# A graph-attention edge pass: half of each group's sums half a group later, and PSUM banks cleared by ScalarE

## The chip, the cores and the metric

The kernel runs on one core of one Trainium2 chip. The metric is the device time of one execution in microseconds (us). Three runs of the kernel before took 6020.36 us in the median (5996.07 to 6022.79).

## The reference

A graph neural network of two attention layers over 6,250 nodes and 100,000 edges sorted by destination, each layer with a feed-forward net, and then a feed-forward net for the half of the nodes with the largest gate:

```python
for l in range(2):
    xn = layernorm(h)                         # 6250 x 256, 8 heads of 32
    q, k, v = xn @ wq, xn @ wk, xn @ wv
    scores = sum_d(q[dst] * k[src]) * scale   # one per edge and head
    m = segment_max(scores, dst)
    ex = exp(scores - m[dst])
    z = segment_sum(ex, dst)
    agg = segment_sum(ex / z[dst] * v[src], dst)
    h = h + agg @ wo
    h = h + gelu(layernorm(h) @ w1) @ w2
```

Every edge thus needs q of its destination, k and v of its source, and sums over all edges that share a destination.

## The kernel before, in words

A planning phase sorts the work into steps; a node pass computes q, k and v; then for each of two layers an edge pass, a merge of partial sums and a node pass follow; a selection ends the program. The change is in the edge pass and in the planning's tables for it.

A **step** is 128 consecutive edges against one block of 128 destination nodes. There are 832 steps a layer, in 104 **groups** of 8 (`G`), or four **pairs** of steps. The current step's block only stays or rises by one. Each engine runs the same loop over groups, four groups to an iteration, so that tiles with two or four buffers have fixed places (`turn` is buffer, iteration and place). The order inside a group is written out by hand in `WEAVE`; each engine's program walks that list and picks out what it does. Engines wait for each other by counters (`dve_p`, `act_p`, `pe_p`: `wait` and `tick`).

What happens to a group:

- SyncE (`load_idx`, `load_rel`, `load_rest`, `load_flags`, `store_ends`) loads indices, relative destinations, tables and flags two to four groups ahead, one queue in program order. `load_rest` loads four tables (`tab`, `regs_q`, `regs_s`, `regs_a`) into one of four slots when VectorE has scaled the last values and ScalarE has copied the last end sums of the group that held the slot.
- GpSimd gathers rows of k and v by an indirect DMA per step (L652) into `kv`, which has four lanes; it waits for TensorE's end sums of the lane's last group.
- VectorE makes a one-hot matrix from `rel` (`spread`, L676). TensorE multiplies it with `qc` to lay q out per edge (`spread_q`, L780, "q"), two steps a pair, into two PSUM buffers, two pairs ahead of their use. VectorE multiplies k by it (L694, "product") and reduces to scores (L701, "score").
- TensorE transposes the scores (L803). VectorE runs two segmented maximum scans along the edges (L716 "up", L723 "top"), TensorE transposes the maxima back (L812), VectorE subtracts (L728) and stores them (L729), and ScalarE takes exp (L874).
- For each pair ("tail" 0 to 3) VectorE makes a selection matrix (L737) and scales the values by exp (L743); TensorE then adds selection times values into a PSUM bank (L825, "sums"), and ScalarE copies the bank of the block before into `acc` (L887), for each step whether or not the block has changed. After tail 1 and tail 3 TensorE also computes sums for the first and last destination of each step ("ends", L836), which ScalarE copies (L893).

There are four PSUM banks for the sums (`psa`, `SUMS = 4`); block b uses bank b mod 4. Sums are added with `start=False`. Before the sums of a step, TensorE runs a matmul of zeros of 2 columns with `start=True` into the bank of block b + 1 (L823), after which the first sums written there replace what was in it:

```python
for j in (2 * m, 2 * m + 1):
    here, ahead = place[2 * (j % 2)], place[2 * (j % 2) + 1]
    t.matmul(psa[:, bass.ds(ahead, 2)], zeros[:, :], zeros[:, 0:2], start=True, stop=True, ...)
    pe_p.tick(t.matmul(psa[:, bass.ds(here, QC)], sel[:, j, :], kv[:, turn[0], j, D:ROW],
                       start=False, stop=True, ...), turn, f"sums{j}")
```

The banks and columns come from registers, which TensorE and ScalarE load from `regs_q`, `regs_s` and `regs_a` (`values_of`, L468). Before a pair's sums TensorE waits until ScalarE has copied for both steps of the pair before.

All four tails of group g - 1 stand in the body of group g. TensorE's queue in a body is: q of pair 2, maxima transposed, q of pair 3, tail 0, tail 1 with ends, q of pair 0 of the next group, tail 2, q of pair 1 of the next group, tail 3 with ends, scores transposed.

Of the kernel before, what the change touches and what calls it, by code (L numbers as in the profile page):

```python
# [23 lines left out]
P = 128  # L24
# [121 lines left out]
def plan_steps(nc, src, dst, dram, keep):  # L146

    with Phase(nc) as ctx:
# [32 lines left out]
        regs_s = sb("regs_s", [P, SC, 2], I32)  # L181
        regs_a = sb("regs_a", [P, SC, 2], I32)
# [60 lines left out]
        def _(dve):  # L243
# [33 lines left out]
            for ahead, place in ((0, regs_s[:, :, 0]), (1, regs_s[:, :, 1]), (SUMS - 1, regs_a[:, :, 0])):  # L277
# [81 lines left out]
        def _(sp):  # L359
# [15 lines left out]
            sp.dma_start(dram["regs_s"].rearrange("(c p) w -> p c w", p=P), regs_s[:, :, :]).then_inc(s_store, 16)  # L375
# [36 lines left out]
def constants(nc, keep):  # L412

    with Phase(nc) as ctx:
# [17 lines left out]
        def _(dve):  # L432
# [40 lines left out]
def edge_pass(nc, layer, dram, keep):  # L473

    with Phase(nc) as ctx:
# [19 lines left out]
        zeros = sb("zeros", [P, P], BF16)  # L495
# [44 lines left out]
        def groups_of(eng, body):  # L540

            body((0, None, 0), first=True)
            body((1, None, 0))
            body((2, None, 0))
            body((3, None, 0))
            with eng.Fori(0, GROUPS // 4 - 2) as k:
                for r in range(4):
                    body((r, k, 1))
            for g in range(GROUPS - 4, GROUPS):
                body((g % 4, None, g // 4), end=g == GROUPS - 1)  # L550

# [9 lines left out]
        def _(sp):  # L561
# [15 lines left out]
            def load_rest(turn, wait=True):  # L577
                if wait:
# [6 lines left out]
                sp.dma_start(regs_q[:, slot, :],  # L585
                             dram["regs_q"].rearrange("(o s) -> o s", o=1)[:, bass.ds(number(turn, G), G)])\
                    .then_inc(s, 16)
                for regs, name in ((regs_s, "regs_s"), (regs_a, "regs_a")):
                    sp.dma_start(regs[:, slot, :],
                                 dram[name].rearrange("(o s) w -> o (s w)", o=1)[:, bass.ds(number(turn, 2 * G), 2 * G)])\  # L590
                        .then_inc(s, 16)
# [73 lines left out]
        def _(dve):  # L665
            v = nc.vector
            v.memset(zeros[:, :], 0.0).then_inc(s_clear, 1)
            v.memset(psa[:, :], 0.0).then_inc(s_clear, 1)
# [16 lines left out]
            def body(turn, first=False, end=False):  # L685
                before = None if first else later(turn, -1)
                for what, m in WEAVE:
                    lane = turn[0] % 2
# [1170 lines left out]
```

## Time and profile before

| | |
|---|---|
| median of 3 runs | 6020.36 us (5996.07 to 6022.79) |
| profiled execution | 6036.41 us, span 6034.7 us |
| mean granted TensorE clock | 0.863 of full speed |
| TensorE busy (matmul) | 4451.0 us, 74% |
| VectorE busy | 3755.0 us, 62% |
| GpSimd busy | 1716.0 us, 28% |
| ScalarE busy | 1525.7 us, 25% |

Busy times are of one execution. Matmuls are pipelined and their ends are modelled, so TensorE's busy time says less than its starts. An instruction's idle time is that of its engine just before it, with the work whose end released it; "issue" is time in which it waited for nothing that the profile shows, "remote" a wait whose releaser the profile does not find.

### The profile page before, as it was taken

How to read it: one execution, taken by the hardware profiler on the slowest of the kernel's cores; microseconds unless marked ns; L12 is line 12 of the kernel's file. 1: busy time of each engine (PE TensorE's matmuls, PEld its weight loads, DVE VectorE, ACT ScalarE, POOL GpSimd, SP SyncE). 2: the span in 40 equal slices, each digit the busy share in tenths (PEclk: the TensorE clock that was granted, in tenths of full speed). 3: DMA queues.
4: the chain of work that ended last, by engine and by line, in shares of the span. 5: the costliest groups of instructions: out<-in, count | busy, mean ns of one | idle time of the engine just before them, and what ended most of it. 6: DMA issues, size and time to landing. Idle time of an engine off the chain costs nothing. (4 is left out here: it accounts for less than half of the span.)

```text
span 6034.7 us, 99009 instructions
## 1 busy us (share of the span) xinstructions
PE 4451.0 (74%) x21698; PEld 2959.4 (49%) x21699; DVE 3755.0 (62%) x10282; ACT 1525.7 (25%) x4157; POOL 1716.0 (28%) x1734
## 2 busy tenths in 40 slices
PE   3665777777777775688886777777777765999995
PEld 1332444444444443566664444444444433888884
DVE  5886666666666665566664666666666654565665
ACT  0110222222222221122221222222222211444442
POOL 1002445444544440000003455555545410000000
PEclk8777888888888886799997888988888876999997
DMA  3113445555555540111113555555555521000001
GB/s 65 57 56 104 138 142 158 152 145 149 157 151 147 151 142 14 55 43 43 40 43 117 149 156 157 161 157 155 154 152 151 156 63 44 24 22 23 23 21 48
DMA packets 350245, 616.00 MB, mean 102 GB/s; under 512 B 109990, under 2 KB 201446, under 8 KB 350022
## 3 DMA queue, kind: packets, MB, share of 16 engines
q0 software_dynamic: 136960, 447.68, 25.2%
q1 hardware_dynamic: 213222, 167.59, 10.0%
q8 instruction: 27, 0.44, 0.0%
q14 instruction: 36, 0.29, 0.0%
HBM read 563.04 MB, written 52.82 MB: 102 GB/s over the span
## 5 line engine op out<-in xcount | busy, mean ns | idle before, releaser
L652 POOL DMA_INDIRECT edge_kv<-kv,edge_idx x1664 | 1671.6, 1005 | 2912.8 <-DMA edge_idx<-step_src 1244.8
L825 PE MATMUL edge_sums<-edge_kv,edge_sel 128*128 128x272 f32 x3328 | 1281.6, 506 | 0.0
L887 ACT COPY acc<-edge_sums x1664 | 641.2, 385 | 1749.5 <-PE edge_sums L825 1168.6
L780 PE MATMUL edge_q<-qc,edge_spread 128*128 x3328 | 985.7, 423 | 92.6 <-issue 77.5
L694 DVE TENSOR_TENSOR edge_kv<-edge_kv,edge_q 128x512 f32<-128x512 f32 x832 | 558.4, 671 | 397.8 <-PE edge_q L780 372.4
L780 PEld LDWEIGHTS edge_q<-qc,edge_spread 128*128 128x128 f32 x3328 | 637.6, 208 | 336.7 <-issue 264.1
L825 PEld LDWEIGHTS edge_sums<-edge_kv,edge_sel 128*128 128x128 f32 x3328 | 591.3, 222 | 188.6 <-issue 78.2
L823 PE MATMUL edge_sums<-edge_zeros 128*128 128x2 bf16 x1664 | 294.2, 177 | 459.0 <-ACT acc L887 171.0
L743 DVE TENSOR_TENSOR edge_kv<-edge_kv 128x512 f32<-128x512 f32 x832 | 565.9, 680 | 0.0
L701 DVE TENSOR_REDUCE edge_score<-edge_kv 128x16 f32<-128x512 f32 x832 | 556.4, 669 | 0.2
L823 PEld LDWEIGHTS edge_sums<-edge_zeros 128*128 128x128 bf16 x1664 | 176.8, 106 | 774.5 <-issue 715.7
L716 DVE TENSOR_TENSOR_SCAN edge_up<-edge_flags,edge_turned 64x128 f32<-64x128 f32 x208 | 85.7, 412 | 719.4 <-PE edge_turned L803 465.0
L737 DVE TENSOR_TENSOR edge_sel<-cols,edge_tab 128x256 f32<-128x256 f32 x832 | 343.2, 412 | 0.0
L836 PE MATMUL edge_end_sums<-edge_kv,edge_tab 128*2 128x272 f32 x3328 | 312.4, 452 | 0.0
L812 PE MATMUL edge_turned<-ident,edge_top 64*128 64x64 f32 x208 | 51.5, 248 | 301.2 <-DVE edge_top L723 220.3
L1541 PE MATMUL middle_ph<-middle_xt,middle_w 128*128 128x128 f32 x1568 | 232.6, 311 | 44.0 <-ACT middle_xt L1612 44.0
L1693 POOL IOTA final_node_i<- 128x49 int32 x1 | 0.2, 172 | 892.2 <-ACTq L71 892.2
L1541 PEld LDWEIGHTS middle_ph<-middle_xt,middle_w 128*128 128x128 f32 x1568 | 219.1, 223 | 55.8 <-ACT middle_xt L1612 55.8
L1565 PE MATMUL first_ph<-first_w_qkv,first_xt 128*128 128x512 f32 (+1 forms) x392 | 198.2, 665 | 44.0 <-ACT first_xt L1612 44.0
L1541 PE MATMUL last_ph<-last_xt,last_w 128*128 128x128 f32 x1568 | 197.6, 280 | 44.0 <-ACT last_xt L1612 44.0
L893 ACT COPY edge_ends<-edge_end_sums 128x272 f32<-128x272 f32 x416 | 160.6, 386 | 217.5 <-PE edge_end_sums L836 146.7
L812 PEld LDWEIGHTS edge_turned<-ident,edge_top 64*128 64x128 f32 x208 | 28.3, 136 | 379.3 <-issue 346.9
(348 smaller groups left out, 5591.3 us busy)
## 6 DMA issues: line engine op xcount, KB each, us to landing
edge_rel<-step_rel SPq DMA_DIRECT2D x208, 256.0 KB
edge_kv<-kv,edge_idx POOLq DMA_INDIRECT x1664
edge_flags<-step_flags SPq DMA_DIRECT2D x416, 32.0 KB
kv<-first_kv_out SPq DMA_DIRECT2D x49, 256.0 KB
kv<-middle_kv_out SPq DMA_DIRECT2D x49, 256.0 KB
end_rows<-edge_ends SPq DMA_DIRECT2D x416, 8.5 KB
h<-first_h SPq DMA_DIRECT2D x49, 128.0 KB
middle_h_in<-h SPq DMA_DIRECT2D x49, 128.0 KB
```

The costliest lines, as they stand in the source:

```text
L652: nc.gpsimd.indirect_dma_start(kv[:, turn[0], j, 0:KV], None, dram["kv"], bass.IndirectOffsetOnAxis(ap=idx[:, turn[0], j:j + 1], axis=0)). ...
L694: dve_p.tick(v.tensor_tensor(k_rows, k_rows, psq[m % QBUFS][:, :, :], ALU.mult), turn, f"product{m}")
L701: dve_p.tick(v.tensor_reduce(score[:, lane, 2 * m * H:2 * (m + 1) * H].rearrange("p (j h) -> p j h", h=H), k_rows.rearrange("p j (h d) -> ...
L737: dve_p.tick(v.tensor_tensor(sel[:, at:at + 2, :], bc(keep["cols"][:, :].unsqueeze(1), [P, 2, P]), bc(tab[:, turn[0], 2 * m:2 * m + 2, 0:1 ...
L743: dve_p.tick(v.tensor_tensor(values, values, bc(kv[:, turn[0], 2 * m:2 * m + 2, KV:KV + H].unsqueeze(3), [P, 2, H, DH]), ALU.mult), turn, ...
L780: mm = t.matmul(psq[m % QBUFS][:, j % 2, :], spread[:, turn[0] % 2, j * P:(j + 1) * P], qc[:, bass.ds(at[j % 2], D)], start=True, stop=True)
L823: t.matmul(psa[:, bass.ds(ahead, 2)], zeros[:, :], zeros[:, 0:2], start=True, stop=True, skip_group_check=True)
L825: pe_p.tick(t.matmul(psa[:, bass.ds(here, QC)], sel[:, j, :], kv[:, turn[0], j, D:ROW], start=False, stop=True, skip_group_check=True), tu ...
L836: mm = t.matmul(pse[32 * q:32 * q + 2, 0:QC], tab[:, turn[0], j, 2:4], kv[:, turn[0], j, D:ROW], start=True, stop=True)
L887: act_p.tick(s.copy(acc[:, bass.ds(at, QC)], psa[:, bass.ds(bank, QC)]), turn, f"acc{j}")
L1541: mm = t.matmul(ph[i][:, c * P:(c + 1) * P], w[:, half, c * P:(c + 1) * P], xt[:, i, half * P:(half + 1) * P], start=(half == 0), stop=(ha ...
L1565: mm = t.matmul(ph[i][:, at:at + n], xt[:, i, half * P:(half + 1) * P], w_qkv[:, half, at:at + n], start=(half == 0), stop=(half == 1))
```

## The change

ScalarE, after its copy of a step's finished bank, copies a tile of zeros (`blank`) into the bank of block b + 2, which held block b - 2. TensorE's openings go; once at the start of a pass it writes zeros with `start=True` to all four banks. `regs_s` falls to one value a step and `regs_a` grows to four (the bank to copy, the column, the bank to clear, a pad), which ScalarE loads for each step.

In the order by hand, tails 2 and 3 of a group become "late" 2 and 3 and stand in the first half of the body two groups on; tails 0 and 1 stand in the second half of the next body. ScalarE gets an order of its own. The last groups' tails are written out behind the loop.

```diff
-            for ahead, place in ((0, regs_s[:, :, 0]), (1, regs_s[:, :, 1]), (SUMS - 1, regs_a[:, :, 0])):
+            link(v.memset(regs_a[:, :, 3], 0))
+            for ahead, place in ((0, regs_s[:, :]), (SUMS - 1, regs_a[:, :, 0]), (SUMS - 2, regs_a[:, :, 2])):
...
-WEAVE = (("product", 0), ("up", 0), ("score", 0), ("top", 0), ("product", 1), ("weigh", 0), ("tail", 0),
-         ("score", 1), ("tail", 1), ("product", 2), ("tail", 2), ("score", 2), ("product", 3), ("tail", 3),
+WEAVE = (("product", 0), ("late", 2), ("score", 0), ("up", 0), ("product", 1), ("top", 0), ("late", 3),
+         ("score", 1), ("weigh", 0), ("product", 2), ("tail", 0), ("score", 2), ("product", 3), ("tail", 1),
          ("score", 3), ("turn", 0))
+ACT_WEAVE = (("late", 2), ("weigh", 0), ("late", 3), ("tail", 0), ("tail", 1))
...
-        regs_s = sb("regs_s", [1, 4, 2 * G], I32)
-        regs_a = sb("regs_a", [1, 4, 2 * G], I32)
+        regs_s = sb("regs_s", [1, 4, G], I32)
+        regs_a = sb("regs_a", [1, 4, 4 * G], I32)
+        blank = sb("blank", [P, QC])
...
+        def owner_of(what, turn, begun):
+
+            if what == "late":
+                return later(turn, -2) if begun >= 2 else None
+            return later(turn, -1) if begun >= 1 else None
...
-            v.memset(psa[:, :], 0.0).then_inc(s_clear, 1)
+            v.memset(blank[:, :], 0.0).then_inc(s_clear, 1)
...
-                        here, ahead = place[2 * (j % 2)], place[2 * (j % 2) + 1]
-                        t.matmul(psa[:, bass.ds(ahead, 2)], zeros[:, :], zeros[:, 0:2], start=True, stop=True,
-                                 skip_group_check=True)
-                        pe_p.tick(t.matmul(psa[:, bass.ds(here, QC)], sel[:, j, :], kv[:, turn[0], j, D:ROW],
+                        pe_p.tick(t.matmul(psa[:, bass.ds(place[j % 2], QC)], sel[:, j, :], kv[:, turn[0], j, D:ROW],
                                            start=False, stop=True, skip_group_check=True), turn, f"sums{j}")
...
-            t.matmul(psa[:, 0:2], zeros[:, :], zeros[:, 0:2], start=True, stop=True, skip_group_check=True)
+            for bank in range(SUMS):
+                t.matmul(psa[:, bank * BANKED:bank * BANKED + QC], zeros[:, 0:P], zeros[:, 0:QC], start=True, stop=True,
+                         skip_group_check=True)
...
-                return values_of(nc, "Activation", regs_a[0:1, turn[0], 4 * m:4 * m + 4], (BLOCKS - 1) * QC)
+                return values_of(nc, "Activation", regs_a[0:1, turn[0], 4 * j:4 * j + 4], (BLOCKS - 1) * QC)
...
-                elif what == "tail":
-                    if m + 1 < PAIRS:
-                        places[m + 1] = columns_at(turn, m + 1)
+                elif what in ("tail", "late"):
                     for j in (2 * m, 2 * m + 1):
-                        bank, at = places[m][2 * (j % 2)], places[m][2 * (j % 2) + 1]
+                        place = places[0] if j == 0 and 0 in places else columns_at(turn, j)
+                        bank, at, spent = bank_of(place[0]), place[1], bank_of(place[2])
...
-                        act_p.tick(s.copy(acc[:, bass.ds(at, QC)], psa[:, bass.ds(bank, QC)]), turn, f"acc{j}")
+                        s.copy(acc[:, bass.ds(at, QC)], psa[:, bass.ds(bank, QC)])
+                        act_p.tick(s.copy(psa[:, bass.ds(spent, QC)], blank[:, :]), turn, f"acc{j}")
```

In the order after, TensorE's queue in a body of group g is: q of pair 2, late 2 (of group g - 2), q of pair 3, maxima transposed, late 3 with ends, q of pair 0 of the next group, tail 0 (of group g - 1), q of pair 1 of the next group, tail 1 with ends, scores transposed.

## Rows read from the trace of the kernel before

**Rows 1.** Windows of both edge passes, L694 alone: stretch, us, busy (count), clock, DMA share, GB/s
```profile
660.00:2200.00 1540.00, 251.49 (x375) 0.85 0.52 150
3300.00:4800.00 1500.00, 251.53 (x375) 0.88 0.54 154
```
**Rows 2.** Groups of VectorE, 660 to 2200 us: busy, mean ns, idle before and releasers
```profile
L694 DVE TENSOR_TENSOR edge_kv<-edge_kv,edge_q 128x512 f32<-128x512 f32 x375 | 251.6, 671 | 164.9 <-PE edge_q L780 164.9
...
L716 DVE TENSOR_TENSOR_SCAN edge_up<-edge_flags,edge_turned 64x128 f32<-64x128 f32 x94 | 38.7, 412 | 327.5 <-PE edge_turned L803 218.2 <-remote 96.6 <-issue 12.7
...
L728 DVE TENSOR_TENSOR edge_below<-edge_score,edge_turned 128x64 f32<-128x64 f32 x93 | 19.9, 214 | 86.0 <-remote 71.9 <-PE edge_turned L812 11.3 <-issue 2.8
```
**Rows 3.** Windows of two single groups: PE, PEld, DVE, ACT, POOL busy, clock, DMA, GB/s
```profile
4062.70:4076.10 13.40, 11.48 (x60) 6.80 (x61) 10.28 (x21) 4.10 (x11) 7.38 (x8) 0.98 0.63 182
...
4091.30:4110.80 19.50, 14.23 (x59) 7.93 (x58) 10.33 (x21) 4.11 (x11) 8.41 (x9) 0.74 0.44 127
```
**Rows 4.** Timeline of TensorE in an undisturbed group: start us, us, instructions [idle before]
```profile
3839.00 0.17 PE L823 MATMUL edge_sums<-edge_zeros 128*128 128x2 bf16 x1 [0.65 <-issue]
...
3840.90 1.13 PE L780 MATMUL edge_q<-qc,edge_spread 128*128 x4
3841.87 0.17 PE L823 MATMUL edge_sums<-edge_zeros 128*128 128x2 bf16 x1
...
3842.44 0.17 PE L823 MATMUL edge_sums<-edge_zeros 128*128 128x2 bf16 x1
...
3843.01 1.03 PE L780 MATMUL edge_q<-qc,edge_spread 128*128 x4
3843.87 0.17 PE L823 MATMUL edge_sums<-edge_zeros 128*128 128x2 bf16 x1
...
3845.17 0.64 PE L836 MATMUL edge_end_sums<-edge_kv,edge_tab 128*2 128x272 f32 x8
3845.74 0.30 PE L803 MATMUL edge_turned<-ident,edge_score 128*64 128x128 f32 x1
3845.88 1.03 PE L780 MATMUL edge_q<-qc,edge_spread 128*128 x4
3849.10 0.24 PE L812 MATMUL edge_turned<-ident,edge_top 64*128 64x64 f32 x1 [2.19 <-DVE edge_top L723]
3849.66 1.12 PE L780 MATMUL edge_q<-qc,edge_spread 128*128 x4 [0.32 <-issue]
3850.86 0.17 PE L823 MATMUL edge_sums<-edge_zeros 128*128 128x2 bf16 x1
```
**Rows 5.** Timeline of ScalarE in the same group, one pair of steps
```profile
3839.96 0.39 ACT L887 COPY acc<-edge_sums  x1 [1.10 <-PE edge_sums L825]
3840.55 0.39 ACT L887 COPY acc<-edge_sums  x1 [0.20 <-PE edge_sums L825]
```
**Rows 6.** Register loads of ScalarE: min/median/max ns, first and last start
```profile
L468 ACTq TENSOR_LOAD <-edge_regs_a x832: 303/308/518, 561.8 to 4918.0; - x167
```
**Rows 7.** Timeline of VectorE in an undisturbed group: selection, scaling, score
```profile
4069.40 0.41 DVE L737 TENSOR_TENSOR edge_sel<-cols,edge_tab 128x256 f32<-128x256 f32 x1
4069.73 0.68 DVE L743 TENSOR_TENSOR edge_kv<-edge_kv 128x512 f32<-128x512 f32 x1
4070.33 0.68 DVE L701 TENSOR_REDUCE edge_score<-edge_kv 128x16 f32<-128x512 f32 x1
```
**Rows 8.** Groups of GpSimd, 660 to 2200 us
```profile
L652 POOL DMA_INDIRECT edge_kv<-kv,edge_idx x752 | 750.0, 997 | 791.6 <-PE edge_end_sums L836 570.1 <-issue 188.6 <-remote 28.6
```
**Rows 9.** Waits of SyncE's queue over the span: us in total, times, longest
```profile
SPq L138 <- DVE edge_spread L676: 688.0, 150, 10.1
...
SPq L138 <- ACT edge_ends L893: 322.4, 129, 9.9
```
**Rows 10.** Timeline of SyncE's queue in the group from 4110.8 us
```profile
4117.17 0.23 SPq L589 DMA_DIRECT2D edge_regs_a<-step_regs_a  x1
```
**Rows 11.** Timeline of TensorE while the clock is at its lower level
```profile
1569.11 2.08 PE L780 MATMUL edge_q<-qc,edge_spread 128*128 x4
```

More of the change, by code:

```diff
@@ L540, in groups_of @@
         def groups_of(eng, body):
[L542 to L545, printed above, removed]
+            for g in range(4):
+                body((g, None, 0), begun=g)
             with eng.Fori(0, GROUPS // 4 - 2) as k:
@@ L683, in table, with body @@
                 dve.wait_ge(s_table[lane], value if k is None else k * 64 + value)
-            def body(turn, first=False, end=False):
-                before = None if first else later(turn, -1)
+            def body(turn, begun=4, end=False):
                 for what, m in WEAVE:
                     lane = turn[0] % 2
+                    owner = owner_of(what, turn, begun)
                     if what == "product":
@@ L696, in body @@
                         if m == 0 and not end:
-                            spread_of(later(turn, 1), first)
+                            spread_of(later(turn, 1), begun == 0)
                     elif what == "score":
@@ L704, in body @@
                     elif what == "up":
-                        if not first:
-                            scan_up(before)
-                    elif not first:
-                        rest(before, what, m, is_first(before))
+                        if owner is not None:
+                            scan_up(owner)
+                    elif owner is not None:
+                        rest(owner, what, m, is_first(owner))
             def scan_up(turn):
@@ L748, in _ @@
             groups_of(dve, body)
-            scan_up((3, None, GROUPS // 4 - 1))
-            for what, m in WEAVE:
-                rest((3, None, GROUPS // 4 - 1), what, m)
+            rest(later(LAST_TURN, -1), "late", 2)
+            scan_up(LAST_TURN)
+            rest(LAST_TURN, "top", 0)
+            rest(later(LAST_TURN, -1), "late", 3)
+            rest(LAST_TURN, "weigh", 0)
+            for m in range(PAIRS):
+                rest(LAST_TURN, "tail", m)
         @block.tensor
@@ L782, in spread_q, with ahead_of, body @@
                 pe_p.tick(mm, turn, f"q{m}")
-            def body(turn, first=False, end=False):
+            def ahead_of(turn, m, places, begun):
+                pair = (m + PAIRS // 2) % PAIRS
+                owner = owner_of("late" if m < PAIRS // 2 else "tail", turn, begun)
+                if owner is not None:
+                    places[pair] = sums_at(owner, pair)
+            def body(turn, begun=4, end=False):
                 places = {}
@@ L793, in body @@
                             at = q_at(owner, pair)
-                        if m > 0 and not first:
-                            places[m] = sums_at(later(turn, -1), m)
+                        ahead_of(turn, m, places, begun)
                         spread_q(owner, pair, at)
@@ L798, in body @@
                             at = q_at(ahead, next_pair)
-                    elif what == "product" and m > 0 and not first:
-                        places[m] = sums_at(later(turn, -1), m)
+                    elif what == "product":
+                        ahead_of(turn, m, places, begun)
                     elif what == "turn":
@@ L803, in body @@
                         pe_p.tick(t.transpose(pst, score[:, turn[0] % 2, :], keep["ident"][:, :]), turn, "score_t")
-                    elif not first:
-                        rest(later(turn, -1), what, m, places, is_first(later(turn, -1)))
+                    elif owner_of(what, turn, begun) is not None:
+                        rest(owner_of(what, turn, begun), what, m, places, is_first(owner_of(what, turn, begun)))
             def rest(turn, what, m, places, earliest=False):
@@ L843, in _ @@
             groups_of(pe, body)
-            for what, m in WEAVE:
-                if what != "up":
-                    rest((3, None, GROUPS // 4 - 1), what, m, {})
+            rest(later(LAST_TURN, -1), "late", 2, {})
+            rest(LAST_TURN, "top", 0, {})
+            rest(later(LAST_TURN, -1), "late", 3, {})
+            for m in range(PAIRS):
+                rest(LAST_TURN, "tail", m, {})
         @block.scalar
@@ L866, in rest @@
                 lane = turn[0] % 2
-                if what == "top":
+                if what == "weigh":
                     lane_, k, c = turn
@@ L871, in rest @@
                     places[0] = columns_at(turn, 0)
-                elif what == "weigh":
                     dve_p.wait(act, turn, "below")
```

57 lines of the change are left out of this document (32 added, 25 removed).

## Prediction

> **What bounds the kernel now.** I read the page's totals and slices first: no engine is full over the span, so waits set the end. The slices show two stretches in which GpSimd works; these are the two edge passes, and the diff touches only them and the planning ahead of them. The windows over both passes give the unit of the argument [rows 1]: VectorE multiplies by q (L694) four times a group, 375 times in 1540 us and 375 times in 1500 us, so a group takes 16.4 and 16.0 us, mean 16.2, and there are 208.
>
> VectorE's groups of instructions say where it waits [rows 2]: over those first 94 groups 327.5 us ahead of the first scan (L716, which needs TensorE's transpose of the scores), 164.9 us ahead of the product (L694, which needs q) and 86.0 us ahead of L728 (which needs the transposed maxima): 3.5, 1.75 and 0.9 us a group. All three are waits for TensorE. Single groups come in two kinds [rows 3]: one of 13.4 us at a granted clock of 0.98 and one of 19.5 us at 0.74, with the same 10.3 us of work on VectorE. So 13.4 us is an undisturbed group, and 16.2 - 13.4 = 2.8 us is the mean loss to disturbances.
>
> TensorE's order of work shows why an undisturbed group takes 13.4 us though nothing is full [rows 4]. From tail1 at 3839.00 on it runs without a gap to the score transpose at 3845.74 and q at 3845.88. Then it is idle 2.19 us until VectorE's second scan lets it transpose the maxima (3849.10), does one q, and starts tail0 at 3850.86. It is a ring: score transpose, two scans, maxima, exp, scaled values, all four sums pairs, and behind them in TensorE's queue the next score transpose. VectorE's work and TensorE's are laid partly end to end instead of side by side: 6.9 us from 3839.00 to 3845.88, 5.0 on to 3850.86, the rest in tail0 and its hand-off to ScalarE.
>
> **The change, part by part.**
>
> *Openings removed.* 8 opening matmuls a group go (L823). A step with one takes 3842.44 - 3841.87 = 0.57 us [rows 4]; q's four passes of 256 columns take 3843.87 - 3843.01 = 0.86, 0.215 each, so two passes of 272 columns need 0.457. An opening costs 0.11 us, 0.9 us a group (bounds: nothing, if the step is set by its hand-offs, and 0.17, the row's own duration: 0 to 1.4 a group). A sums pair falls from 1.14 to 0.91.
>
> *ScalarE's second copy and its own register load per step.* A step costs ScalarE 0.59 us now (3839.96 to 3840.55, [rows 5]). A second copy adds up to 0.39 by the row of the first; no row shows ScalarE writing zeros to PSUM, so both ends are kept: nothing if it streams behind the first, 0.39 if in line. A four-value load stands once per step rather than per two steps, 0.308 us [rows 6], hidden behind the copies or not. A step takes 0.59 to 1.29; I take 0.98 (copy in line, load hidden), since the two copies are alike. ScalarE then works 8 x 0.98 and two copies of end sums and an exp, some 9 us a group (up to 11.5): not the bound by itself, but TensorE waits for it before each pair. The wait between tail0 and tail1 is 0.65 us now [rows 4]; with the first step longer by 0.39 and the last by 0.39 it is 1.43 us (0.65 to 1.74). A rule speaks against this: the Trainium skill (Runtime: NRT & Kernel Launch, "Instruction fetch mechanics") gives some 200 ns per register for such a load even in bulk; four would be 0.8 us, and by an estimate from that page a step takes up to 1.78 us, each wait 2.23 and TensorE's round, below, 12.6 rather than 9.8. The trace does not agree with it: 832 loads of four values have a median of 308 ns.
>
> *The new order.* TensorE's queue becomes: late2, q, maxima, late3, ends, q, tail0, q, tail1, ends, score transpose, q. With q 0.97 (3840.90 to 3841.87), ends 0.57 (3845.17 to 3845.74), score transpose 0.14, maxima 0.56 (3849.10 to 3849.66) [rows 4]: four pairs 3.64; between late2 and late3 1.53; to tail0 1.54; to tail1 max(0.97, 1.43) = 1.43; back to late2 1.68. Sum 9.8 us (10.6 with ScalarE's wait at 1.74 in all four places). ScalarE's wait is covered by a q and more everywhere except once. The score transpose no longer stands behind tail2 and tail3, and VectorE has late2's select and scale and a score reduction between product0 and the scan: 0.33 and 0.60 us of spacing, and a score row as long as the scaling's [rows 7], so 1.5 us more cover. The maxima get as much ahead of L728.
>
> So VectorE (10.3), TensorE (9.8) and GpSimd are near each other: GpSimd's gathers cost (750.0 + 188.6)/752 = 1.25 us, 10.0 a group [rows 8]; the DMA engines, at 0.63 in a group of 13.4 us [rows 3], would be at 0.75 in one of 11.2. SyncE waits (688.0 + 322.4)/208 = 4.9 us of a group for two others [rows 9], so it works 11.3 at most. An undisturbed group cannot go under 10.3; I add 0.9 for hand-offs, as the engines run in order with a group of slack: 11.2 us (10.4 to 12.0).
>
> *Disturbances.* Of the 2.8 us, (96.6 + 71.9)/94 = 1.8 us are waits put down to "remote" ahead of L716 and L728 [rows 2]: waits that no row of TensorE ends. The one ahead of L716, 1.0, goes behind the new cover; the one ahead of L728, 0.8, stays. The other 1.0 us is the low clock, and stays: 1.8 left.
>
> *Moved.* SyncE's load of the tables waits for ScalarE's second end sums, now in mid-group; the four table transfers, flags, indices and the next rel stand behind it in SyncE's queue, and TensorE needs the registers for a q two groups on. Now the last table goes out 4117.17 - 4110.8 = 6.4 us into the group [rows 3, 10], and TensorE asks for it behind the q of 3849.66, 7.8 us after the q that opens that group was done (3841.87, [rows 4]): 13.4 + 7.8 - 6.4 = 14.8 us later. In the new order the end sums are copied after some eight instructions of VectorE (estimate from [rows 7]: 4.3 us), a pair (0.9), two steps of ScalarE (2) and a copy: some 8 us in, the last of four issues (0.23 us each by [rows 10], and a little between) about 1.3 later, and TensorE asks about 3 us into the next group: 11.2 + 3 - 9.3 = 4.9 us to land. I cost this at nothing; without that cover each us late is a us of every group, 208 us. The kv lane comes free half a group later, covered by four lanes. The clearing memset shrinks and the drain of each pass grows by two pairs, a few us in all, dropped.
>
> Sum: 11.2 + 1.8 = 13.0 us a group, (16.2 - 13.0) x 208 = 666 us off the profiled execution of 6036.4: 5370. The median of the runs is 16 us lower, so 5355.
>
> **The rivals.**
>
> *The clock stays as uneven as it is* (0.25). The disturbances remain whole: 11.2 + 2.8 = 14.0 us, 458 off, 5560. For it: TensorE still stops briefly before a pair. Against: its 2.19 us stop goes. The Trainium skill (TensorE: Matmul & The Clock Gate, "A second HAM failure mode: psum-queue depth-cycling") says that short idling between groups of matmuls that cycle through PSUM banks makes the clock swing; by that rule this rival is the outcome, and the granted 0.85 and 0.88 of both passes agree with it.
>
> *Transfers become the bound* (0.10). GpSimd at 10.0 of 11.2 us and tables 4.9 us early: if that costs 2 us a group on top of the forecast, 15.0 us, 250 off, 5770. Against: the DMA engines are not full.
>
> *VectorE's wait only moves* (0.06): score transposes late again because the late pairs queue ahead of q: about 15.5, 146 off, 5875.
>
> *Slower: TensorE falls to its lower level and stays* (0.09). The granted clock has two levels, 1.2 and 2.4 GHz. At the lower one a q takes 2.08 us [rows 11] for the 0.97 above, so the new order's work doubles: pairs 7.3, gaps 3.1, 3.1, 1.9 and 3.4, 18.8 us a group. A granted 0.85 is 30% of the time at the lower level. If ScalarE's waits leave TensorE so idle that it is there over two thirds of the time, 11.2 + 0.67 x 7.6 = 16.3, no gain; at 80% a group takes 17.3, 229 us more: 6250. Against: in the new order each of these waits has a q in it, and at the lower level TensorE has hardly a gap.
>
> **How the numbers follow.** Forecast 0.50, 5355; its own range, groups of 11.4 to 14.0 us, is 5020 to 5560. The rivals reach to 6250; leaving out the last two, 80% lie in 4990 to 5790 (the low end: 11.2 us with no disturbance). Within 0.5%, 30 us, is what runs of this kernel can hardly tell from no change: 0.03, between the rival that only moves the wait and the slower one. Faster 0.88, slower 0.09.
>
> **What would show it.** The idle time ahead of L716 should fall from 3.5 us a group to under 1; VectorE's 10.3 us of work stay and fill over 75% of the pass; ScalarE has two copies a step some 1 us apart, and TensorE's stop before tail1 is near 1.4 us; groups of 11 to 12 us at full clock appear; the granted clock is 0.85 or more. I am wrong if ScalarE's step is over 1.5 us, if TensorE's stop moves in front of the late pairs, or if the clock falls.

## Result and the profile after

The changed kernel takes 5631.07 us, the median of ten runs (5581.01 to 5664.12), against 6021.58 for the kernel before in the same measurement: a ratio of 0.9344, 95% interval 0.9313 to 0.9374. That is 390 us less, where 665 were forecast. The profiled execution took 5655.35 us.

In the changed kernel the product is L703 (L694 before), the upward scan L725 (L716), the subtraction of the maxima L737 (L728), TensorE's q L793, score transpose L822, sums L840 and end sums L851; ScalarE copies sums to `acc` in L907, writes zeros in L908 and copies end sums in L914; GpSimd gathers in L661. The first view is the windows over both edge passes, for L703 alone, with the columns of [rows 1]:

```profile
660.00:2000.00 1340.00, 250.46 (x374) 0.89 0.61 172
3200.00:4450.00 1250.00, 230.73 (x344) 0.90 0.60 170
```

Four products a group: 4 x 1340 / 374 = 14.3 us and 4 x 1250 / 344 = 14.5 us, mean 14.4, where [rows 1] give 16.2 and the prediction 13.0. (16.2 - 14.4) x 208 = 374 us of the 390 are gained there: the gain lies in the edge passes, as forecast, and is too small by 1.4 us a group.

VectorE's groups of instructions over the first pass, 94 groups, answer to [rows 2]:

```profile
L703 DVE TENSOR_TENSOR edge_kv<-edge_kv,edge_q 128x512 f32<-128x512 f32 x374 | 250.7, 670 | 57.2 <-PE edge_q L793 35.9 <-remote 19.4 <-issue 1.7
...
L725 DVE TENSOR_TENSOR_SCAN edge_up<-edge_flags,edge_turned 64x128 f32<-64x128 f32 x94 | 38.7, 412 | 197.5 <-PE edge_turned L822 140.3 <-remote 44.2 <-issue 12.7
...
L737 DVE TENSOR_TENSOR edge_below<-edge_score,edge_turned 128x64 f32<-128x64 f32 x93 | 20.2, 217 | 116.4 <-remote 82.3 <-PE edge_turned L830 18.0 <-issue 15.8
```

Ahead of the product VectorE now waits 0.6 us a group instead of 1.75, ahead of the upward scan 2.1 instead of 3.5, and ahead of the subtraction 1.2 instead of 0.9. The new cover of 1.5 us ahead of the scan and the subtraction did not swallow these two waits.

A stretch of the timeline shows what VectorE and the others wait for (start us, us, instruction, count, idle time before it):

```profile
1510.89 0.64 PE L851 MATMUL edge_end_sums<-edge_kv,edge_tab 128*2 128x272 f32 x8
...
1511.99 0.40 ACT L908 COPY edge_sums<-edge_blank 128x272 f32 x1
1512.02 0.94 POOL L661 DMA_INDIRECT edge_kv<-kv,edge_idx  x1 [0.30 <-issue]
...
1512.62 1.18 PE L840 MATMUL edge_sums<-edge_kv,edge_sel 128*128 128x272 f32 x4
...
1513.96 0.39 ACT L914 COPY edge_ends<-edge_end_sums 128x272 f32<-128x272 f32 x1 [1.57 <-remote]
...
1514.24 0.39 ACT L907 COPY acc<-edge_sums  x1
...
1514.70 1.43 POOL L661 DMA_INDIRECT edge_kv<-kv,edge_idx  x1 [1.74 <-remote]
```

TensorE's end sums are over at 1511.53 by the trace, but ScalarE, idle from 1512.39 on, copies them only at 1513.96, and GpSimd goes on 0.7 us after that. This is what "remote" stands for here: TensorE's semaphore rises late. For a count, I set every rise of TensorE's semaphores that the trace has in both passes against the end of the last matmul before it that raises the semaphore, and call the rise (and the post that makes it) late when it comes over 0.5 us behind. Before, 24% of them are late, in the changed kernel 35%. Of VectorE's and ScalarE's recorded rises under 1% are late.

Both traces lack some rises: the changed kernel's has 2594 of TensorE's 3328 and 2520 of VectorE's 4368, while the traces without gathers, below, have all but a few. The starts of the waiting instructions say the same, and their records are all there. Before, VectorE stands idle ahead of the upward scan in 206 of 208 groups and starts it on average 0.78 us behind the end of the score transpose, without gathers 0.07 us; ScalarE's exp starts 0.03 us behind VectorE's subtraction in both.

When TensorE's late rises come, several come together: the end sums at 1513.94, a q and two sums at 1514.00, 1514.04 and 1514.08, though their matmuls end 0.4 us and more apart. The Trainium skill (TensorE: Matmul & The Clock Gate, "The cost: per-tile semaphore tail") says that increments of a semaphore by matmuls packed as tiles are made one after the other, some 26 ns each by its fit. These four come 42 to 59 ns apart, so the trace agrees with the order and not with the size; it looks like finished work whose posts were held back together.

### The profile page after: what moved, and what is told of

Its sections match the earlier page's. It is cut to its first block and busy times, and to the rows that moved or that the text cites. A ratio compares the mean times of both kernels' runs of the same rounds, so it can differ in the third digit from the quotient of the medians.

```text
span 5653.6 us, 98238 instructions
## 1 busy us (share of the span) xinstructions
PE 4125.1 (73%) x20040; PEld 2834.5 (50%) x20041; DVE 3759.2 (66%) x10283; ACT 1997.7 (35%) x5821; POOL 1846.2 (33%) x1734
## 3 DMA queue, kind: packets, MB, share of 16 engines
q1 hardware_dynamic: 213222, 167.60, 10.6%
## 5 line engine op out<-in xcount | busy, mean ns | idle before, releaser
L661 POOL DMA_INDIRECT edge_kv<-kv,edge_idx x1664 | 1801.7, 1083 | 2431.8 <-DMA edge_idx<-step_src 1246.9
L840 PE MATMUL edge_sums<-edge_kv,edge_sel 128*128 128x272 f32 x3328 | 1068.1, 448 | 652.5 <-ACT edge_sums L908 421.0
L907 ACT COPY acc<-edge_sums x1664 | 643.0, 386 | 1329.7 <-PE edge_sums L840 506.2
L840 PEld LDWEIGHTS edge_sums<-edge_kv,edge_sel 128*128 128x128 f32 x3328 | 631.8, 208 | 940.8 <-issue 838.1
L793 PE MATMUL edge_q<-qc,edge_spread 128*128 x3328 | 966.0, 416 | 151.9 <-issue 81.2
L793 PEld LDWEIGHTS edge_q<-qc,edge_spread 128*128 128x128 f32 x3328 | 633.0, 205 | 403.3 <-issue 322.9
L908 ACT COPY edge_sums<-edge_blank 128x272 f32 x1664 | 658.6, 396 | 0.0
L703 DVE TENSOR_TENSOR edge_kv<-edge_kv,edge_q 128x512 f32<-128x512 f32 x832 | 558.0, 671 | 141.9 <-PE edge_q L793 62.9
L725 DVE TENSOR_TENSOR_SCAN edge_up<-edge_flags,edge_turned 64x128 f32<-64x128 f32 x208 | 85.7, 412 | 462.6 <-PE edge_turned L822 320.8
L851 PE MATMUL edge_end_sums<-edge_kv,edge_tab 128*2 128x272 f32 x3328 | 303.2, 440 | 0.0
L914 ACT COPY edge_ends<-edge_end_sums 128x272 f32<-128x272 f32 x416 | 161.2, 387 | 212.3 <-remote 134.1
L737 DVE TENSOR_TENSOR edge_below<-edge_score,edge_turned 128x64 f32<-128x64 f32 x208 | 45.1, 217 | 278.6 <-remote 206.2
L1568 PEld LDWEIGHTS last_ph<-last_xt,last_w 128*128 128x128 f32 x1568 | 185.2, 194 | 55.8 <-ACT last_xt L1639 55.8
L1568 PE MATMUL last_ph<-last_xt,last_f 128*128 128x128 f32 x1568 | 185.7, 277 | 0.5 <-ACT last_xt L1633 0.5
```

The costliest lines, as they stand in the source:

```text
L661: nc.gpsimd.indirect_dma_start(kv[:, turn[0], j, 0:KV], None, dram["kv"], bass.IndirectOffsetOnAxis(ap=idx[:, turn[0], j:j + 1], axis=0)). ...
L703: dve_p.tick(v.tensor_tensor(k_rows, k_rows, psq[m % QBUFS][:, :, :], ALU.mult), turn, f"product{m}")
L793: mm = t.matmul(psq[m % QBUFS][:, j % 2, :], spread[:, turn[0] % 2, j * P:(j + 1) * P], qc[:, bass.ds(at[j % 2], D)], start=True, stop=True)
L840: pe_p.tick(t.matmul(psa[:, bass.ds(place[j % 2], QC)], sel[:, j, :], kv[:, turn[0], j, D:ROW], start=False, stop=True, skip_group_check=T ...
L851: mm = t.matmul(pse[32 * q:32 * q + 2, 0:QC], tab[:, turn[0], j, 2:4], kv[:, turn[0], j, D:ROW], start=True, stop=True)
L907: s.copy(acc[:, bass.ds(at, QC)], psa[:, bass.ds(bank, QC)])
```

## Experiments

Ratios are against the kernel before, measured beside each run. "Late" is the share of late rises, "clock" the granted clock of the passes. The kernels without gathers still gather in the first four groups of each pass; behind these, in the middle of the passes, no rise of TensorE comes more than 0.05 us late, in the changed kernel without gathers as in the one before without them.

| kernel | us | ratio, 95% interval | us a group | late | clock |
|---|---|---|---|---|---|
| before | 6021.58 | 1 | 16.2 | 24% | 0.85, 0.88 |
| changed | 5631.07 | 0.9344 (0.9313 to 0.9374) | 14.4 | 35% | 0.89, 0.90 |
| order alone | 5524.59 | 0.9239 (0.9185 to 0.9294) | 13.8 | 37% | 0.91, 0.92 |
| zero write alone | 6052.61 | 1.0113 (1.0072 to 1.0154) | 16.2 | 17% | 0.86, 0.86 |
| changed, no gathers | 4899.17 | 0.8181 (0.8149 to 0.8214) | 10.6 | 0.7% | 1.00 |
| changed, narrow gathers | 5703.20 | 0.9519 (0.9473 to 0.9565) | 14.6 | 37% | 0.89 |
| no gathers, GpSimd busy | 4901.37 | 0.8157 (0.8129 to 0.8185) | 10.6 | 0.7% | 1.00 |
| before, no gathers | 5324.65 | 0.8865 (0.8834 to 0.8896) | 12.7 | 0.5% | 1.00 |
| order alone, no gathers | 4848.83 | 0.8067 (0.8039 to 0.8095) | 10.4 | 0.7% | 1.00 |
| order, all sums later | 5596.41 | 0.9303 (0.9267 to 0.9339) | 14.1 | 27% | 0.91, 0.89 |
| order, transpose earlier | 5709.44 | 0.9546 (0.9506 to 0.9586) | 14.6 | 37% | 0.90, 0.89 |
| the same, subtraction later | 5654.43 | 0.9437 (0.9392 to 0.9483) | 14.5 | 36% | 0.89, 0.90 |
| the same, ScalarE's wait looser | 5651.53 | 0.9452 (0.9411 to 0.9492) | 14.4 | 38% | 0.89, 0.88 |
| order, GpSimd with pauses | 5624.76 | 0.9410 (0.9358 to 0.9462) | 14.3 | 12% | 0.95, 0.95 |

**The two halves of the change.** The new order with the openings on TensorE, against the changed kernel:

```diff
+                        t.matmul(psa[:, bass.ds(ahead, 2)], zeros[:, :], zeros[:, 0:2], start=True, stop=True,
+                                 skip_group_check=True)
...
-                        s.copy(acc[:, bass.ds(at, QC)], psa[:, bass.ds(bank, QC)])
-                        act_p.tick(s.copy(psa[:, bass.ds(spent, QC)], blank[:, :]), turn, f"acc{j}")
+                        act_p.tick(s.copy(acc[:, bass.ds(at, QC)], psa[:, bass.ds(bank, QC)]), turn, f"acc{j}")
```

> The new order alone: openings stay small matmuls on TensorE, ScalarE makes one copy per step. Theory A, the order carries the gain: an undisturbed group is 11.3 us as in the changed kernel, plus up to 0.9 us for eight openings, less what TensorE now waits for ScalarE (421 us over 193 waits in the changed kernel, 2.0 us per group at most); with the 3.1 us of disturbances that the changed kernel has this is 14.0 to 15.0 us per group, 5550 to 5760 us. Theory B, the zero write carries half of the gain or more: 5830 us or above.

The zero write alone, in the kernel before, whose order stays:

```diff
-                        t.matmul(psa[:, bass.ds(ahead, 2)], zeros[:, :], zeros[:, 0:2], start=True, stop=True,
-                                 skip_group_check=True)
...
-                        act_p.tick(s.copy(acc[:, bass.ds(at, QC)], psa[:, bass.ds(bank, QC)]), turn, f"acc{j}")
+                        s.copy(acc[:, bass.ds(at, QC)], psa[:, bass.ds(bank, QC)])
+                        act_p.tick(s.copy(psa[:, bass.ds(spent, QC)], blank[:, :]), turn, f"acc{j}")
```

> The zero write alone, in the order of before. Theory A, the order carries the gain: TensorE saves at most 0.9 us per group, its stop before the second pair of sums grows from 0.65 to 1.4 us, so between 0.9 us per group faster and 0.4 us slower: 5830 to 6100 us, nearest to 6020. Theory B, the zero write carries half of the gain or more: 5830 us or below.

The order alone takes 0.9239, and its interval lies below that of the whole change: it is the fastest kernel of this study that computes everything. Theory A stands, and more, as the time lies below its range: the zero write costs 1.1% by itself (1.0113), and the two ratios 0.9239 and 0.9344 say 1.1% again. Where it shows is in TensorE's waits, ahead of the sums, of the changed kernel and then of the order alone (us in total over the span, times, longest):

```profile
PE edge_sums L840 <- ACT edge_sums L908: 421.0, 193, 8.6
```
```profile
PE edge_sums L839 <- ACT acc L908: 224.4, 132, 6.5
```

**Without gathers.** Late posts come where GpSimd gathers. In the changed kernel, of 258 rises due more than 1 us behind the last gather, with none about to start, 2 are late; of those due inside one, 24% of the sums and 75% of the end sums are. So the gathers were left out after the first four groups of each pass, in four kernels; rows already there are used again, and the index loads and VectorE's waits for the rows go with them:

```diff
-            with pool.Fori(0, GROUPS // 4 - 1) as k:
-                for r in range(4):
-                    rows((r, k, 1))
...
-                        dve_p.tick(v.tensor_tensor(k_rows, k_rows, psq[m % QBUFS][:, :, :], ALU.mult),
+                        dve_p.tick(v.tensor_tensor(aside[:, :, :], k_rows, psq[m % QBUFS][:, :, :], ALU.mult),
```

> The changed kernel without GpSimd's gathers after the first four groups (old rows are used again; products and weighted values go to a buffer aside, so that nothing grows). Theory G, TensorE's semaphore posts come late because of the gathers: late posts (over 0.5 us behind the matmul's end) fall from 34% to under 5%, groups to the fit's base of 11.3 us, which is 3.1 us x 208 = 645 us below the changed kernel, about 5000 us. Theory C, the lower clock or something on TensorE itself is the cause: late posts stay above 20%, groups above 13.5 us, 5450 us or more.

> The kernel before without gathers after the first four groups (old rows used again, products and weighted values aside). If its undisturbed groups of 13.4 us are what the order allows, groups of 13.2 to 13.5 us throughout and the clock full: about 2.8 us x 208 = 580 us below before, 5400 to 5450 us, and the change without gathers would be worth 2.8 us per group. Rival: late posts sit in the 13.4 us too; then 12.5 us or less, 5250 us or below.

> The new order with the openings on TensorE and one copy per step on ScalarE, without gathers after the first four groups. Theory S, the zero write is neutral by itself, and costs 0.6 us per group only where late posts reach ScalarE's longer step: groups of 10.5 to 10.8 us, 4880 to 4930 us, as the changed kernel without gathers. Theory P, the openings are 0.9 us per group of TensorE's round and show where nothing else waits: groups of 11.2 us or more, 5020 us or more. Theory L, the zero write costs by its own length: below 4860 us.

Windows of one stretch, for the product alone, of the kernel before without gathers, the changed one without, and the order alone without, in that order:

```profile
700.00:1600.00 900.00, 192.06 (x284) 1.00 0.10 29
```
```profile
700.00:1600.00 900.00, 229.12 (x339) 1.00 0.12 34
```
```profile
700.00:1600.00 900.00, 233.30 (x347) 1.00 0.12 35
```

12.7, 10.6 and 10.4 us a group at full clock, and in none of the three do any two of 180 groups differ by more than 0.9 us. Theory G stands: without gathers no post is late, and the clock does not fall once. Theory C, which put the loss on the clock or on TensorE itself, falls: the lower clock goes with the gathers too. The 11.3 us and the 3.1 us of disturbances that the expectations give the changed kernel were estimates; by these runs they are 10.6 and 14.4 - 10.6 = 3.8.

For the kernel before, both theories missed: 12.7 us lie between 13.2 and 12.5. So the groups of 13.4 us were not undisturbed; but that late posts sit in them isn't shown. In the group of [rows 3] no recorded rise is more than 0.19 us late. VectorE waits 3.1 us ahead of the scan there, 2.2 without gathers, and the group begins behind a stop of 3.85 us ahead of its first product.

The one large wait left is ahead of the upward scan, and it is not there at all in the changed kernel (groups of VectorE, 700 to 1600 us, before without gathers, then changed without):

```profile
L694 DVE TENSOR_TENSOR edge_aside<-edge_kv,edge_q 128x512 f32<-128x512 f32 x284 | 192.1, 676 | 11.1
...
L716 DVE TENSOR_TENSOR_SCAN edge_up<-edge_flags,edge_turned 64x128 f32<-64x128 f32 x71 | 29.2, 412 | 154.9 <-PE edge_turned L805 154.9
...
L728 DVE TENSOR_TENSOR edge_below<-edge_score,edge_turned 128x64 f32<-128x64 f32 x71 | 14.9, 209 | 0.0
```
```profile
L703 DVE TENSOR_TENSOR edge_aside<-edge_kv,edge_q 128x512 f32<-128x512 f32 x339 | 229.1, 676 | 13.3
...
L725 DVE TENSOR_TENSOR_SCAN edge_up<-edge_flags,edge_turned 64x128 f32<-64x128 f32 x85 | 34.2, 402 | 0.0
...
L737 DVE TENSOR_TENSOR edge_below<-edge_score,edge_turned 128x64 f32<-128x64 f32 x84 | 17.8, 212 | 15.5 <-PE edge_turned L832 13.0
```

154.9 / 71 = 2.2 us a group, and the two kernels differ by 12.68 - 10.63 = 2.05. That is the whole of what the change does by itself.

With the lines of the kernels with gathers this also tells what gathers add to each of VectorE's waits in the first pass. Before, it is 1.3 us a group ahead of the scan, 1.6 ahead of the product and 0.9 ahead of the subtraction; after, 2.1, 0.45 and 1.1. The total hardly changes, 3.8 and 3.6 us; what the order takes from the product's wait comes back at the other two.

Between the last two rows of windows the zero write costs 10.63 - 10.40 = 0.23 us a group, 49 us: theory P, that openings on TensorE show once nothing else waits, falls, and so does theory S, that the zero write is neutral; 4848.83 us lies under 4860, where theory L has it: the zero write costs even where no post is late. In the order alone without gathers the trace has TensorE busy for 899.67 of 900 us with the openings (its matmul ends are modelled) and VectorE for 886.50, and still the groups are the shortest. Without openings TensorE waits 190.9 us, 0.9 a group, for ScalarE's zero write (the changed kernel without gathers), and in the order alone without gathers for no copy of the edge passes that the list of its longest waits shows:

```profile
PE edge_sums L842 <- ACT edge_sums L910: 190.9, 409, 1.5
```

**What of a gather does it.** A quarter of the bytes with as many gathers and rows; and GpSimd kept at work without gathers:

```diff
-                        kv[:, turn[0], j, 0:KV], None, dram["kv"],
+                        kv[:, turn[0], j, 0:wide], None, dram["kv"].rearrange("r (a b) -> (r a) b", b=wide),
```

> The changed kernel with as many gathers as before, each of a quarter of the bytes (128 of 512 columns of a row, from a narrower view; products and weighted values go to a buffer aside). Theory G1, it is GpSimd's work of issuing a gather that holds TensorE's posts: late posts stay at 25% or more, groups at 14 us, 5570 us or more. Theory G2, it is the bytes that the gathers move: late posts fall under 10%, groups to 11.5 to 12.5 us, 5030 to 5250 us.

```diff
+                    for i in range(3):
+                        n = 3 * j + i
+                        if n:
+                            pool_p.wait(pool, turn_, f"busy{n - 1}", beside=s_clear)
+                        pool_p.tick(nc.gpsimd.memset(busy[:, n % 2, :], 0.0), turn_, f"busy{n}")
```

> The changed kernel without gathers after the first four groups, as in the run without gathers (4899 us, groups of 10.6 us, no late posts), but GpSimd kept at work in their place: where each gather stood it writes zeros three times into a small buffer. Theory W, any work of GpSimd holds TensorE's posts: a share of late posts above 15% and groups above 12.5 us, 5290 us or more. Theory D, it is the issue of an indirect transfer alone: late posts under 2%, groups of 10.5 to 10.9 us, 4880 to 4960 us.

Windows for the product alone, of the narrow gathers, then of GpSimd at work without gathers:

```profile
700.00:1600.00 900.00, 165.70 (x245) 0.89 0.22 61
```
```profile
700.00:1600.00 900.00, 228.60 (x339) 1.00 0.12 34
```

With 61 GB/s instead of 173 the groups stay at 14.6 us and the late share at 37%: theory G1, not the bytes. (It is even 1.9% slower than the changed kernel; why isn't shown.) The gather takes GpSimd about as long as before, 1038 ns on average against 1083. And with GpSimd writing zeros, 5.7 us of a group (4800 writes of 239 ns, 24 a group), nothing is late: theory D, not GpSimd's being busy. What holds TensorE's posts is the gather itself, that is, its issue or the handling of its 128 rows. The Trainium skill (DMA: Bandwidth & Descriptors, "SWDGE vs HWDGE vs iDMA") says that for transfers issued from GpSimd software on GpSimd works out a pair of descriptors for each piece and writes them to rings in SBUF, which transfers from SyncE do without; a gather whose time hardly depends on its bytes agrees with that. Why TensorE's semaphores should wait for it, no run here shows. Nor does one show whether the recording of an execution has a part in it: every time here is of an execution whose span and clock were recorded, and it is in the kernels with gathers that the trace lacks rises.

**Getting around it.** Four kernels shifted work so that fewer late posts would be met, and one broke up the stream of gathers. All start from the order alone.

```diff
-         ("score", 1), ("weigh", 0), ("product", 2), ("tail", 0), ("score", 2), ("product", 3), ("tail", 1),
-         ("score", 3), ("turn", 0))
+         ("score", 1), ("weigh", 0), ("product", 2), ("tail", 0), ("score", 2), ("product", 3), ("score", 3),
+         ("turn", 0), ("tail", 1))
```

> The new order with the openings on TensorE, and the score transpose moved ahead of the second pair of sums, so that it waits neither for ScalarE nor behind the end sums that let GpSimd go on with gathers. Theory G, late posts while gathers are issued make the groups long, and the transpose's post is the one that VectorE meets (2.1 us per group ahead of the upward scan): 12.4 to 13.2 us per group, 5230 to 5400 us. Rival, the lateness only moves to the maxima's transpose or the sums: 13.6 us or more, 5480 us or more.

On top of this order, first the subtraction a product later, then instead of that TensorE's wait for ScalarE looser by a step:

```diff
-         ("score", 1), ("weigh", 0), ("product", 2), ("tail", 0), ("score", 2), ("product", 3), ("score", 3),
+         ("score", 1), ("product", 2), ("weigh", 0), ("score", 2), ("tail", 0), ("product", 3), ("score", 3),
```

> As the run with the score transpose ahead, and the subtraction that waits for the maxima's transpose a product later on VectorE. Theory G: 0.3 to 0.8 us per group less than that run, 60 to 170 us. Rival: the exponential and the weighted values behind it come too late and VectorE waits there; no gain, or up to 100 us more than that run.

```diff
-                        act_p.wait(pe, turn, f"acc{2 * m - 1}")
...
+                        if j > 1 or not earliest:
+                            act_p.wait(pe, turn if j > 1 else later(turn, -1), f"acc{(j - 2) % G}")
```

> As the run with the score transpose ahead, and TensorE waits ahead of each sum for the copy of two steps before instead of the last copy of the pair before. If ScalarE's copies are what late posts make long (224 us of TensorE's waits in the new order alone), 0.3 to 0.8 us per group less than that run; rival: TensorE's own posts are held, so that it meets ScalarE one step later all the same: within 40 us of that run.

All three are slower than the order alone. VectorE's first waits of the first of them (us in total, times, longest):

```profile
DVE edge_below L735 <- remote: 261.9, 42, 20.1
DVE edge_below L735 <- issue: 196.0, 53, 6.0
DVE edge_below L735 <- PE edge_turned L828: 191.2, 84, 6.1
```

The wait ahead of the upward scan is gone from this list, and ahead of the subtraction there are 649 us instead of 251 in the order alone: the rival is right, the lateness is met elsewhere. The later subtraction wins back 55 us, just short of its range, and the looser wait 58, between the ranges of its two theories. With all sums a group later nothing is gained either (the diff is the order, `late` for all four pairs):

```diff
+WEAVE = (("product", 0), ("late", 0), ("score", 0), ("product", 1), ("up", 0), ("late", 1), ("score", 1), ("top", 0),
+         ("product", 2), ("late", 2), ("score", 2), ("weigh", 0), ("product", 3), ("late", 3), ("score", 3), ("turn", 0))
```

> The new order with the openings on TensorE, and all four pairs of sums a whole group later, so that between the score transpose and the upward scan VectorE has 3.9 us of other work instead of 3.2, and between the transpose of the maxima and the subtraction that waits for it 2.4 us instead of 1.8. Theory G, the groups are long because late posts reach VectorE at these two waits (2.1 and 1.1 us per group): they fall to half or less, 12.0 to 12.8 us per group, 5160 to 5320 us. Rival: the late posts reach it at the products or the sums instead, 13.5 us or more, 5460 us or more.

```profile
DVE edge_below L734 <- PE edge_turned L826: 620.3, 199, 8.2
```

3 us in each of 199 groups, in a place that had 0.3 us a group of this kind in the order alone. The time is the rival's, but the wait is ahead of the subtraction and not of products or sums; and the late share fell from 37% to 27% without a gain, so it matters where a late post is met. In this order the maxima's transpose stands right behind the end sums whose post lets GpSimd start the next gathers. That reading is argued from the order, not tested.

The last run puts a pause behind every second gather:

```diff
+                    if not first and j % 2 == 1:
+                        for n in (j - 1, j):
+                            if n:
+                                pool_p.wait(pool, (lane, turn[1], 0), f"pause{n - 1}", beside=s_clear)
+                            pool_p.tick(nc.gpsimd.memset(pause[:, n % 2, :], 0.0), (lane, turn[1], 0), f"pause{n}")
```

> The new order with the openings on TensorE, and GpSimd writing zeros twice into a small buffer behind every second gather, about 0.65 us, so that gathers no longer follow one another every 1.25 us more than twice; its own work is then some 12.6 us per group. Theory R, held posts get out when the stream of gathers breaks: late posts fall from 37% to under 25%, and groups come to GpSimd's 12.6 to 13.3 us, 5270 to 5420 us. Rival, each gather holds posts whatever follows it: late posts stay at 30% or more, and with the slower stream 14.0 us or more per group, 5570 us or more.

GpSimd's timeline in it, and VectorE's longest wait:

```profile
1505.15 0.95 POOL L662 DMA_INDIRECT edge_kv<-kv,edge_idx  x1 [0.52 <-issue]
1506.41 0.95 POOL L662 DMA_INDIRECT edge_kv<-kv,edge_idx  x1 [0.30 <-issue]
1507.35 0.58 POOL L669 MEMSET edge_pause<- 128x148 f32 x2
1508.45 0.95 POOL L662 DMA_INDIRECT edge_kv<-kv,edge_idx  x1 [0.52 <-issue]
```
```profile
DVE edge_kv L709 <- DMA edge_kv<-kv,edge_idx: 632.2, 473, 4.0
```

Gathers start 1.26 and 2.04 us apart in turn. Late posts fall from 37% to 12%, the clock rises to 0.95, and of the 140 late posts left in the first pass 120 land 1.4 to 2.0 us behind the last gather's start, in the pauses. In the order alone 241 of 385 land 1.4 us or more behind one, while gathers follow each other at 1.25 us: held posts get out where the stream breaks. As to the mechanism theory R is right; the time, 5624.76 us, lies in the rival's range: two gathers now take 3.3 us, 13.2 us a group, and VectorE waits 632 us for the gathered rows. A shorter pause wasn't tried.

## Why the prediction was right or wrong

- **Where the gain lies**: right. It is in the edge passes, and VectorE's work there stays 963.47 us in 93.5 groups, 10.3 us a group (72% of the stretch, where over 75% was named).
- **The change is worth 2.2 us in a group that nothing disturbs (13.4 to 11.2)**: right in size. Without gathers it is 2.05 us, and it is the wait ahead of the upward scan that goes, as said. Both levels were too high: 12.7 and 10.6 us where nothing is late, against VectorE's floor of 10.3. The 0.9 us added for hand-offs are 0.3.
- **TensorE's round of 9.8 us**: near. In a stretch of one group, 1500.0 to 1510.6 us of the changed kernel without gathers, it is busy 9.65 us.
- **The disturbances fall from 2.8 to 1.8 us a group**: this is the step that failed. Between runs with and without gathers they are 16.2 - 12.7 = 3.5 us before and 14.4 - 10.6 = 3.8 after; the term that was to be -1.0 measured +0.3. 1.3 us x 208 = 270 us, and the median missed the forecast by 276; 5631 lies above the forecast's own range, 5020 to 5560, and only the wider one that takes in the rivals holds it. As levels, 11.2 + 1.8 became 10.6 + 3.8: the miss of 2.0 us in the second term was by luck made smaller by 0.6 in the first. I read the waits put down to "remote" as stops of a fixed length that 1.5 us more cover would hide. They are held posts. The wait ahead of the product, 1.6 us of the loss before, was not among the disturbances at all; 1.0 us was put on the clock instead. A faster group brings the same eight gathers into less time (GpSimd busy for 750 of 1540 us before, 814 of 1340 after), so that more posts may fall due in one; that this is why the loss did not shrink is argued, not tested, as the late share also moves with the order of the work (17% with the zero write alone, at the same 16.2 us).
- **The low clock as a loss by itself (1.0 us)**: wrong as a cause. It fell out with the gathers: 1.00 in all four kernels without them. Of 126 stretches at the lower clock in the passes before, 94% begin within 5 us behind a late post, where 45% of all moments lie so. That the stops made by late posts bring the clock down fits this, but no run separates the two. The rule of the Trainium skill (TensorE: Matmul & The Clock Gate, "A second HAM failure mode: psum-queue depth-cycling") that I set beside this rival has TensorE's own short stops for a cause; without gathers TensorE has the same matmuls and banks, stops for ScalarE 0.9 us a group, and the clock stays full, so here that rule does not decide. The rival that disturbances stay whole, 14.0 us and 5560 us, came nearest, for another reason than the one it gave. The rival that VectorE's wait only moves had part of it: the wait ahead of the product fell, that ahead of the subtraction rose.
- **ScalarE's step of 0.98 us and TensorE's stop for it**: the step is near, 1517.68 - 1516.80 = 0.88 us:

```profile
1516.80 0.39 ACT L907 COPY acc<-edge_sums  x1 [0.99 <-PE edge_sums L840]
1517.08 0.40 ACT L908 COPY edge_sums<-edge_blank 128x272 f32 x1
1517.68 0.39 ACT L907 COPY acc<-edge_sums  x1 [0.20 <-ACT edge_sums L908]
```

  The write of zeros is in line behind the copy and as long as it (0.40 and 0.39). The loads hide, as taken. The rule of the Trainium skill (Runtime: NRT & Kernel Launch, "Instruction fetch mechanics"), some 200 ns a register, that would have made a step of 1.78 us does not hold here. TensorE's stop of 1.4 us ahead of tail 1 has a q of 0.97 in it, which leaves 0.46. Without gathers a stop is 190.9 / 409 = 0.47 us, but there are two in a group, ahead of late 3 as well, which was to be covered; with gathers they are 421 us / 208 = 2.0 a group.
- **Openings cost 0.9 us a group on TensorE**: its busy time without gathers falls by 135 us, 0.65 us a group, but it is not on the path: the order alone without gathers is the fastest with them. What replaced them is on it: the zero write costs 1.1%, which the sum of 11.2 us, made of VectorE's work and its hand-offs, had at nothing. Taken as a whole, this half of the change costs time.
- **Tables early enough, transfers no bound**: as forecast. No wait for tables stands among TensorE's largest, and with a third of the bytes moved the time does not fall.
- **The signs named**: the idle time ahead of the scan fell to 2.1 us, not under 1; groups under 12 us appear, 18 of 182 within the passes; the clock is 0.89.
- **The rival of a fallen clock**: wrong; 0.85 and 0.88 became 0.89 and 0.90.

## What to carry to other kernels

A wait that no instruction ends ("remote") is not a fixed length to be covered: find what runs on the other engines while it lasts, take that away once, and only then size what an edit can gain. Price the two halves of a change by themselves, against the same bound: work taken off an engine that does not set the pace gains nothing, and put in line on one that others wait for it costs. When the path is one engine's work and the rest is disturbance, cover in one place moves the wait to the next.

## What the runs showed of the hardware

- TensorE's semaphores rise late (over 0.5 us, up to 8.4) while GpSimd issues gathers of 128 rows: 17% to 38% of the recorded rises with gathers back to back, 12% with a pause after every second, under 1% without; the changed kernel takes 5631 us with gathers and 4899 without. Of VectorE's and ScalarE's recorded rises under 1% are late. With a quarter of the bytes it is 37%, with GpSimd writing zeros instead 0.7%.
- TensorE's granted clock is 0.85 to 0.92 in the passes with gathers back to back, 0.95 with the pauses and 1.00 without gathers.
- A gather of 128 rows takes GpSimd 1.00 us on average before and 1.08 in the changed kernel, with 2 KB a row, and 1.04 with 512 bytes.
- ScalarE's write of 272 columns of zeros to PSUM takes 396 ns, its copy of 272 columns from PSUM to SBUF 386 ns.
